# Moving a 20-step routing iteration into earlier stages, and counting ranks on TensorE instead of VectorE

## The edit

The descent is recorded as a list of its own, `c1s1`. It is fed at points in p2b (one per chunk) and b2 (one per value group and one per query/key group of four), a 28th part at each. What is left of the routing work is fed over 110 iterations of c2 instead of 72. The rank count compares in pieces of 512 columns, writes 0 or 1 as bf16 to one of four slots, and sums over partitions with a matmul against a column of ones in place of a VectorE reduction; the row of the second router then comes back to its partition by a DMA. The scratch row `u_rt` lies elsewhere.

```diff
+    ones_bc, _ = sq("ones_bc", [128, 16], BF16)
-    cscr = sat("cscr", [128, 2048], F32, BIG + 0)
+    cscr_bf = sat("cscr_bf", [128, 2048], BF16, BIG + 0)
-    u_rt = rowt("u_rt", 0, 0, 2, 2048, F32, BIG + 16384)
+    u_rt = rowt("u_rt", 0, 0, 2, 2048, F32, HT + 8192)
+    t32 = rowt("t32", 32, 0, 1, 2048, F32, BC1)
...
+    c1ord = {"vector": S["c1ov"], "scalar": S["c1os"], "gpsimd": S["c1og"]}
+    P.begin_stage(c1ord)
     P.do("gpsimd", lambda E: E.tensor_copy(rl_rt, s_rt), ...
     for it in range(20):
...
+    c1s1 = P.end_stage()
+    c1pts = [0]
+
+    def feed1():
+        c1pts[0] += 1
+        P.feed(c1s1, c1pts[0] / 28.0)
+
     for dc in range(8):
...
+        feed1()
     P.flush("p2b")
...
     for tt in range(16):
...
+        feed1()
     for fc in range(8):
...
+            if tc == 3:
+                feed1()
+    P.feed(c1s1, 1.0)
     P.flush("b2")
...
-    for c in range(16):
-        for r in range(2):
-            kb = cmpw if r == 0 else kbkv
-            P.do("vector", (lambda kb=kb, c=c, r=r: lambda E:
-                            E.tensor_scalar(cscr[:, :], kb[:, :],
-                                            kcol[:, 2 * c + r:2 * c + r + 1], None,
-                                            ALU.is_gt))(),
-                 waits=[(S["c1w"], S["c1w"].n), (S["c1s"], S["c1s"].n)],
-                 drain=True)
-            P.do("vector", (lambda c=c, r=r: lambda E:
-                            E.reduce_sum(rankc[:, 2 * c + r:2 * c + r + 1],
-                                         cscr[:, :], axis=AX.X))(),
-                 inc=S["c1x"], drain=True)
-    for c in range(16):
-        P.do("tensor", (lambda c=c: lambda E:
-                        E.transpose(pMISC[0:2, 0:128], rankc[:, 2 * c:2 * c + 2],
-                                    idf[:, :]))(),
-             waits=[(S["c1x"], S["c1x"].n), (S["c1w"], S["c1w"].n)],
-             inc=S["c1m"])
-        P.do("vector", (lambda c=c: lambda E:
-                        E.tensor_copy(rank_rt[:, 128 * c:128 * c + 128],
-                                      pMISC[0:2, 0:128]))(),
+    KBS, KCW = S["c1s"].n, S["c1w"].n
+    for tc in range(4):
+        for cp in range(16):
+            for r in range(2):
+                kb = cmpw if r == 0 else kbkv
+                slot = (cp % 2) * 2 + r
+                P.do("vector", (lambda kb=kb, cp=cp, r=r, tc=tc, slot=slot:
+                                lambda E:
+                                E.tensor_scalar(
+                                    cscr_bf[:, 512 * slot:512 * slot + 512],
+                                    kb[:, 512 * tc:512 * tc + 512],
+                                    kcol[:, 2 * cp + r:2 * cp + r + 1], None,
+                                    ALU.is_lt))(),
+                     waits=[(S["c1w"], KCW), (S["c1s"], KBS),
+                            (S["c1m"], max(0, S["c1m"].n - 3))],
+                     inc=S["c1v"], drain=True)
+                P.do("tensor", (lambda cp=cp, r=r, slot=slot: lambda E:
+                                E.matmul(pMISC[32 * r:32 * r + 1, 0:512],
+                                         ones_bc[:, 0:1],
+                                         cscr_bf[:, 512 * slot:512 * slot + 512],
+                                         start=(cp == 0), stop=(cp == 15),
+                                         skip_group_check=True))(),
+                     waits=[(S["c1v"], S["c1v"].n), (S["c1w"], S["c1w"].n)],
+                     inc=S["c1m"])
+        P.do("vector", (lambda tc=tc: lambda E:
+                        E.tensor_copy(rank_rt[0:1, 512 * tc:512 * tc + 512],
+                                      pMISC[0:1, 0:512]))(),
              waits=[(S["c1m"], S["c1m"].n)], inc=S["c1w"], drain=True)
+        P.do("vector", (lambda tc=tc: lambda E:
+                        E.tensor_copy(t32[:, 512 * tc:512 * tc + 512],
+                                      pMISC[32:33, 0:512]))(),
+             inc=S["c1w"], drain=True)
+    P.dma("gpsimd", rank_rt[1:2, :], t32[:, :],
+          waits=[(S["c1w"], S["c1w"].n)], inc=S["c1d"])
     P.do("vector", lambda E: E.tensor_add(rank_rt, rank_rt, zp_rt),
-         waits=[(S["c1w"], S["c1w"].n)], inc=S["c1v"], drain=True)
+         waits=[(S["c1w"], S["c1w"].n), (S["c1d"], S["c1d"].n)],
+         inc=S["c1v"], drain=True)
...
-        P.feed(c1stage, (it + 1) / 72.0)
+        P.feed(c1stage, (it + 1) / 110.0)
```

More of the change, by code:

```diff
@@ L375, in build @@
              "av", "rr", "rb", "oe", "fin",
-             "c1p", "c1v", "c1w", "c1s", "c1m", "c1x"]
+             "c1p", "c1v", "c1w", "c1s", "c1m", "c1x", "c1d"]
     names += ["o_vector", "o_scalar", "o_gpsimd",
@@ L382, in build @@
     TAPS = {}
+    PEND = set()
     def tap(nm, t):
@@ L388, in tap @@
         P.dma("sync", tdr, ap,
-              waits=[(s, s.n) for s in S.values() if s.n > 0], inc=S["fin"])
+              waits=[(s, s.n) for s in S.values()
+                     if s.n > 0 and s not in PEND], inc=S["fin"])
         for _e in ("tensor", "vector", "scalar", "gpsimd"):
@@ L407, in build @@
     P.dma("gpsimd", b2allb[:, :], dr["b2all"], inc=S["sgc"])
+    P.dma("gpsimd", ones_bc[:, :], dr["ones_f"][:, 0:16], inc=S["sgc"])
     SD_CONST = S["sdc"].n
@@ L679, in build @@
         cur_eps = max(cur_eps * 0.7, 0.03)
+    c1s1 = P.end_stage()
+    PEND.update(S[k] for k in ("c1p", "c1v", "c1w", "c1s", "c1m", "c1x", "c1d",
+                               "c1ov", "c1os", "c1og"))
+    c1pts = [0]
+    def feed1():
+        c1pts[0] += 1
+        P.feed(c1s1, c1pts[0] / 28.0)
+    for dc in range(8):
+        ld = xload(xs2[dc % 2][:, :], dc, [(S["vec"], max(0, S["vec"].n - 4))])
+        P.do("vector", (lambda d=dc: lambda E:
+                        E.tensor_sub(xlt[:, :], xs2[d % 2][:, :], mB[:, :]))(),
+             waits=ld + [(S["scl"], S["scl"].n)], inc=S["vec"], drain=True)
+        P.do("vector", lambda E: E.tensor_mul(xlt[:, :], xlt[:, :], rB[:, :]),
+             inc=S["vec"], drain=True)
+        P.do("vector", lambda E: E.tensor_mul(xlt[:, :], xlt[:, :], c1B[:, :]),
+             inc=S["vec"], drain=True)
+        P.do("vector", lambda E: E.tensor_add(xlt[:, :], xlt[:, :], c0B[:, :]),
+             inc=S["vec"], drain=True)
+        P.do("vector", (lambda d=dc: lambda E:
+                        E.tensor_scalar(ln2T[:, 2048 * d:2048 * d + 2048], xlt[:, :],
+                                        gam4[:, d:d + 1], gam4[:, 8 + d:8 + d + 1],
+                                        ALU.mult, ALU.add))(),
+             inc=S["vec"], drain=True)
+        feed1()
@@ new lines, in build, with mk, f @@
+    P.flush("p2b")
+    if "ln2T" in debug_taps:
+        tap("ln2T", ln2T)
+    P.dma("gpsimd", wvfull[:, :],
+          dr["wqkv"][:, 1024:1536].rearrange("(c p) f -> p c f", p=128),
+          inc=S["sgw"])
+    P.do("vector", lambda E: E.memset(lk[:, :], 0.0), inc=S["vec"], drain=True)
+    P.do("vector", lambda E: E.memset(vsh[:, :], 0.0), inc=S["vec"], drain=True)
+    vbar = S["vec"].n
+    sgv = S["sgw"].n
+    for tt in range(16):
+        def mk(tt=tt):
+            def f(E):
+                ins = None
+                for dc in range(8):
+                    ins = E.matmul(pch(tt % 2),
+                                   ln2T[:, 2048 * dc + 128 * tt:2048 * dc + 128 * tt + 128],
+                                   wvfull[:, 512 * dc:512 * dc + 512],
+                                   start=(dc == 0), stop=(dc == 7))
+                return ins
+            return f
+        P.do("tensor", mk(), waits=[(S["sgw"], sgv), (S["vec"], vbar),
+                                    (S["vec2"], max(0, S["vec2"].n - 1))],
+             inc=S["mm"])
+        P.do("vector", (lambda tt=tt: lambda E:
+                        E.tensor_copy(vsh[64:128, 512 * tt:512 * tt + 512],
+                                      pch(tt % 2)[0:64, :]))(),
+             waits=[(S["mm"], S["mm"].n)], inc=S["vec3"], drain=True)
+        P.do("vector", (lambda tt=tt: lambda E:
+                        E.tensor_copy(vsh[0:64, 512 * (tt + 1):512 * (tt + 1) + 512],
+                                      pch(tt % 2)[64:128, :]))(),
+             inc=S["vec2"], drain=True)
+        feed1()
@@ new lines, in build, with mk, f @@
+    for fc in range(8):
+        wsem = S[f"sgs{fc % 2}"]
+        P.dma("gpsimd", wst[fc % 2][:, :],
+              dr["wqkv"][:, 128 * fc:128 * fc + 128]
+              .rearrange("(c p) f -> p c f", p=128),
+              waits=[(S["mm2"], max(0, S["mm2"].n - 4)), (S["mm"], S["mm"].n)],
+              inc=wsem)
+        sgn = wsem.n
+        for tc in range(4):
+            k = 4 * fc + tc
+            def mk(fc=fc, tc=tc, k=k):
+                def f(E):
+                    ins = None
+                    for dc in range(8):
+                        ins = E.matmul(pch(k % 2),
+                                       wst[fc % 2][:, 128 * dc:128 * dc + 128],
+                                       ln2T[:, 2048 * dc + 512 * tc:
```

(69 more changed lines are left out.)

## The computation

```python
def _coor_descent(s, k):                    # s: one score per token, twice (q and kv)
    b = -s
    for _ in range(20):
        sb = (s + b) / cur
        a = cur * (logk - logsumexp(sb))
        b = -relu(s + a)
        cur = max(cur * 0.7, 0.03)
    return exp((s + a + b) / cur)
...
scores = _coor_descent(s, 1152)
sel_scores, sel_idx = top_k(scores, 1024)   # rank of each of 2048 scores
...
light_out = _light_attn(x, ...)             # LayerNorm, q/k/v products, windowed attention
idx_q, ... = _route(x, q_route_tok, 1024)
idx_kv, ... = _route(x, kv_route_tok, 1024)
heavy_out = _heavy_attn(rt_q, rt_kv, ...)
```

## Baseline

| what | value |
|---|---|
| time, median of 2 runs | 8581.8 us (8542.21 to 8621.39) |
| profiled execution, its own time | 8481.33 us |
| its span, slowest core | 8479.8 us |
| busy over the span: PE, DVE, ACT, POOL | 5425.4, 3320.3, 1408.7, 305.0 us |
| light attention's 128 score products (L759) | between 500 and 1600 us of the span |
| granted TensorE clock, 600 to 1600 us | 0.50 of full speed |

### Its profile

The page is one execution under the profiler, slowest core; times in us unless marked ns, Lnnn a source line. Parts: engine busy times, 40 slices in busy tenths (PEclk is TensorE's granted clock), DMA queues, the critical chain, the costliest instruction groups (busy, mean ns, idle before and its releaser), DMA issues.

```text
span 8479.8 us, 70928 instructions; the slowest of 8 cores (8410.2 to 8479.8 us)
## 1 busy us (share of the span) xinstructions
PE 5425.4 (64%) x21893; PEld 2078.2 (25%) x22208; DVE 3320.3 (39%) x5936; ACT 1408.7 (17%) x1824; POOL 305.0 (4%) x335
## 2 busy tenths in 40 slices
PE   5230212255555555550888888888988889888897
PEld 1010000023333333210332332323323223232232
DVE  2745464574444444325332333323333323233332
ACT  1012100002222222111111111111111111111111
POOL 0022000000000000000000000000000000000000
PEclk8565555575555555575997999989989989899888
DMA  2110000110000000102111121120111021111110
GB/s 92 45 10 0 0 0 1 44 12 1 1 1 1 1 1 1 36 15 28 19 31 16 16 31 16 31 31 16 31 16 31 16 31 23 24 23 23 20 27 40
DMA packets 149539, 169.20 MB, mean 20 GB/s; under 512 B 55972, under 2 KB 125092, under 8 KB 142772
## 3 DMA queue, kind: packets, MB, share of 16 engines
q0 software_dynamic: 140512, 111.61, 9.0%
q1 hardware_dynamic: 8660, 53.04, 1.8%
HBM read 267.67 MB, written 8.39 MB: 33 GB/s over the span
## 4 chain that ended last, share of the span: by engine, by line
PE 44%; DVE 4%; issue 3%; ACT 1%; DMA 1%; POOL 0%; DVEq 0%; another core or an unknown queue 0%; ACTq 0%; PEldq 0%; POOLq 0%
PE pSIM L1390 22%; PE pSIM L1464 12%; PE pSIM L1395 4%; PE pMISC L1351 2%; PE pMISC L1432 2%; DVE x L1487 1%; PE pSIM L1470 1%; ACT gtmp L1414 1%; DVE gtmp L1419 1%; DVE gTq L1425 1%; DMA b3ce<-b3c 1%; DVE u2sb L1443 0%; PE pSIM L1373 0%; DVE u3sb L1369 0%; DVE u1sb L1364 0%
## 5 line engine op out<-in xcount | busy, mean ns | idle before, releaser
L1464 PE MATMUL pSIM<-gTq,w2b 128*128 128x512 bf16 x4001 | 1189.4, 442 | 315.5 <-DVE gTq L1425 224.6
L1390 PE MATMUL pSIM<-xl2T,w1b 128*128 128x512 bf16 x3984 | 991.2, 391 | 31.1 <-DVE u3sb L1369 24.5
L1487 DVE SCALAR_TENSOR_TENSOR x<-pSIM,x 128x512 f32<-128x512 f32 x1024 | 708.3, 692 | 773.3 <-PE pSIM L1464 433.8
L1390 PE MATMUL pSIM<-xl2T,w3b 128*128 128x512 bf16 x4010 | 979.4, 385 | 4.6 <-issue 0.6
L1419 DVE TENSOR_TENSOR gtmp<-gtmp,gtmp 128x512 bf16<-128x512 bf16 x512 | 217.9, 426 | 1899.6 <-ACT gtmp L1414 1899.6
L1405 ACT ACTIVATE gtmp<-pSIM,b1ce 128x512 bf16<-128x512 f32 x512 | 351.7, 687 | 2966.7 <-PE pSIM L1395 2949.6
L1464 PEld LDWEIGHTS pSIM<-gTq,w2b 128*128 128x128 bf16 x4096 | 384.6, 108 | 1045.1 <-issue 865.6
L1018 PE MATMUL pT<-idbf,attnbf 128*128 128x128 bf16 x2048 | 259.1, 307 | 590.3 <-ACT attnbf L1002 565.3
L797 PE MATMUL pT<-idbf,lattnT 128*128 128x128 bf16 x128 | 33.9, 265 | 752.1 <-DVE lattnT L792 752.1
L1390 PEld LDWEIGHTS pSIM<-xl2T,w1b 128*128 128x128 bf16 x4096 | 365.0, 99 | 524.9 <-issue 195.5
L1390 PEld LDWEIGHTS pSIM<-xl2T,w3b 128*128 128x128 bf16 x4096 | 360.4, 98 | 491.1 <-issue 152.7
(11 more groups left out here) (263 smaller groups left out, 4807.0 us busy)
## 6 DMA issues: line engine op xcount, KB each, us to landing
w1b<-w1q POOLq DMA_DIRECT2D x32, 1024.0 KB, 10.7
w3b<-w3q POOLq DMA_DIRECT2D x32, 1024.0 KB, 14.8
w2b<-w2q POOLq DMA_DIRECT2D x32, 1024.0 KB, 17.2
xs<-xT SPq DMA_DIRECT2D x24, 1024.0 KB, 4.9
xc<-xT SPq DMA_DIRECT2D x16, 1024.0 KB, 5.1
out<-x SPq DMA_DIRECT2D x8, 1024.0 KB, 10.2
wst<-wqkv POOLq DMA_DIRECT2D x8, 256.0 KB, 4.3
cos<-cos SPq DMA_DIRECT2D x1, 1024.0 KB
```

The lines of the kernel that those rows point to most:

```text
L1390: E.matmul(pSIM[:, 512 * bank:512 * bank + 512], wb[:, 512 * dc + 128 * hc:512 * dc + 128 * hc + 128], xl2T[:, 2048 * dc + 512 * tc: 2048 ...
L1464: ins = E.matmul(pch(yb), w2b[par][:, 1024 * hc + 128 * dc: 1024 * hc + 128 * dc + 128], gTq[:, 512 * hc:512 * hc + 512], start=(hc == 0), ...
L1487: E.scalar_tensor_tensor(x1[:, 2048 * dc + 512 * tc: 2048 * dc + 512 * tc + 512], pch(yb), 1.0, x1[:, 2048 * dc + 512 * tc: 2048 * dc + 51 ...
```

## Timing with the edit

Run time went up by 0.54%.

The changed kernel took 8508.08 us (median of 37 runs, 8485.98 to 8683.13), the kernel before 8464.12 us (median of 36 runs) beside it. The ratio is 1.0054, with a 95% interval of 1.0038 to 1.0071: about 45 us slower. The two runs of before that were known ahead of the prediction (8581.8 us) lay 118 us above that median, so stages are compared here, and the total by its ratio. Some executions of either kernel run slower, with a lower granted clock on one die; the ratios leave them out, and the stages are read on cores at the usual clock.

The account below looks back on a forecast made before the run. VectorE's in-order queue was taken to set the pace in p2b, b2 and c2. c2 loses 195 us, p2b and b2 gain 215, rank count and slower feed add 10: +30 us, giving 8610 us, range 8510 to 8700.

Parts of the forecast that it names:

- starting time: Whole kernel: the +30 us was added to 8581.8 us, known from two runs of the kernel before.
- LayerNorm term: p2b: over 10 us of VectorE work per chunk, so mostly reductions and the exponential wait add, about 25 us.
- the rank count is even: c2: 73.1 us reductions, 41 comparisons, about 24 gaps saved; 63 quarter comparisons, 66 stall, 15 copies and DMA paid.
- the slower feed costs a little: c2: feeding the remaining routing work more slowly adds about 5 us.
- Light attention loses some 195 us.: c2: the descent's departure removes 168 us of reductions and waits, plus about 25 of small operations and slowed multiplication.
- The 16 value groups last as long as the chain, 140 us more.: b2: 31.3 us of TensorE work with 11.4 descent steps among it lasts about 170 us, 140 more.
- The first query/key groups wait for weight loads that stand behind the descent in GpSimd's queue, 50 us.: b2, first four query/key groups: next weight load queues behind descent work on GpSimd; about 50 us more, with some lost clock.
- the score product stands behind rank matmuls: c2: score products wait behind rank matmuls that wait for VectorE, 0.9 us in 73 iterations, 66 us.
- It would be faster if the score product's stall stayed hidden and the query/key groups overlapped the chain.: c2 and b2: 66 + 45 us less cost would give about 8500 us, still within 2%.

Follow-up runs that it names:

- the move alone: Descent fed in p2b and b2 as in the change, but old VectorE rank count fed over 72 iterations, against the kernel before: 8495.08 us, ratio 1.0020.

## Afterwards

### Why the prediction was right in its mechanism, and wrong in its starting time and its LayerNorm term

The prediction said: the change takes the 20 steps of the routing descent out of light attention (195 us) and pays 215 us for them in LayerNorm and the light projections, the rank count is even, the slower feed costs a little; +30 us, 8610 us within 8510 to 8700. The time rose, by 0.54% where 0.33% had been forecast (8610 over 8581.8). The way and the mechanism hold; two terms of the sum failed.

The first is where the sum starts. It was added to 8581.8 us, the median of two runs of the kernel before; 36 runs of it have a median of 8464.12 us, 118 us less. This alone put the measured 8508.08 us just under the range: the same +30 from 8464.12 gives 8494. The profiled execution's own time, 8481.33 us, stood in the table beside the two runs and was already 100 us lower. The second is the LayerNorm term, 25 us where 65.0 were measured (below).

**The main cause.** The descent costs more in its new places than it had cost in the old one. In light attention the 20 steps had cost 210.8 us, 10.5 us each (with the move alone light attention went from 1083.4 to 872.6 us). In the new places they cost 248 us, 12.4 us each; in the change it is 11.4 in LayerNorm, 12.3 among the value groups, about 15 among the query/key groups. That is 37.2 us of loss, and the rank count at its slower pace adds 12.4. With the steps taken out of the projections again and put back into light attention, the stages together fell from 1338.5 to 1301.6 us, of 1287.9 before the change.

One step is a serial chain over GpSimd, VectorE and ScalarE, 15.2 us long among the value groups. These groups had needed 37.4 us by themselves, 3.3 us for each of their 11.4 steps, so some 12 us of each step are added. That light attention pays less because its own VectorE work fills more of the chain's waits fits these numbers, but no run shows it. LayerNorm, where VectorE had been busy for 84.1 of 90.8 us, was not cheaper: its steps meet another obstacle there, told below.

- *"Light attention loses some 195 us."* The mechanism was right and the sum a little low: VectorE's reductions and the waits in front of them, plus a slowed multiplication; measured 210.8 us. The slowing is a mean of two kinds: of the 128 multiplications 119 took 0.29 us, and nine, which started while a long GpSimd instruction ran (eight times the descent's subtraction), took 1.88 to 4.58 us, each ending with it.
- *"The 16 value groups last as long as the chain, 140 us more."* Right: 37.4 us became 178.1, with a step every 15.2 us. With one matmul of eight left in each group the stretch still took 176.5 us, so neither TensorE's work nor its clock set it. The mean granted clock there fell from 0.91 to 0.60, a mix of the two levels, 1.2 and 2.4 GHz, as the groups came to stand behind idle times of up to 13.3 us; a matmul went from 379 to 631 ns and cost nothing that can be seen. With the subtraction on VectorE, which shortens the chain, the stretch fell to 154.4 us.
- *"The first query/key groups wait for weight loads that stand behind the descent in GpSimd's queue, 50 us."* Right in kind; measured 43.3 us. TensorE waited 70.1 us for weights there, 5.2 us before.
- *"In LayerNorm mostly the reductions themselves and the wait for the exponential add, about 25 us."* This is the step of the mechanism that failed: measured 65.0 us. Six maximum and six sum reductions take 27.2 us and their scaling 0.9, the waits for the exponential 13.3 us; that is 41.4 us, so the 25 us hold the reductions alone (two of 2.27 us in each of 5.7 steps are 26 us) and nothing for the wait that the prediction names. The rest, 22.5 us, was not in the sum at all: GpSimd's subtraction of 4.48 us and VectorE's additions with both operands in SBUF exclude each other, so five additions took 6.54 in place of 2.29 us (and one subtraction about 1.2 us more). The trace of the kernel before had shown such a collision in light attention, in the nine long multiplications; the prediction counted it as a gain there and did not ask what the subtraction would meet in LayerNorm. With the descent's subtraction on VectorE all additions took 2.29 us. The stage won only 5.1 us by it, since VectorE then had the 13.7 us of subtractions to do and waited 4.0 us in front of them. The Trainium skill's page "SBUF — State Buffer", section "Who interferes with whom", states this: a VectorE instruction with two SBUF inputs contends with a GpSimd instruction that reads SBUF, and the ports that the two engines share are an exclusive lock. The trace agrees, with 6.54 us against 2.29 + 4.48.
- *"The rank count gains nothing: the score product stands behind rank matmuls, 0.9 us in 73 iterations, 66 us; the slower feed adds 5."* Right: +10 us was forecast for both, 12.4 measured on top of the move, and the stall was 0.92 us in 74 iterations, 68.1 us. In all, the wait in front of the score step rose from 44.9 to 106.0 us. What the prediction did not say is that the pace decides: fed over 72 iterations in place of 110, the comparisons lie in 49 iterations and light attention took 867.2 instead of 885.0 us, less than the 872.6 us with the old rank count. The rank change alone, without the move, had its comparisons in 52 iterations and took 7.3 us off light attention.
- *"It would be faster if the score product's stall stayed hidden and the query/key groups overlapped the chain."* Neither came.

In sum: -195 + 215 + 10 was forecast, -211 + 249 + 12 measured on one core's stages. That the two sums lie only 20 us apart is partly luck: LayerNorm was 40 us dearer than forecast, and light attention's larger gain (16 us) and the cheaper query/key groups (7 us) made up for half of it.

### What to carry to other kernels

A serial chain that hops between engines does not become cheap by being moved to where its engines look idle: at each of its hops the instruction that waits blocks whatever stands behind it in that engine's queue. Price the chain by what it adds per step in the old place and in the new one (here 10.5 against 12.4 us), not by idle shares. Look at what the feed puts side by side in a queue: in LayerNorm the sum reduction waited 2.3 us or more for the exponential in the five steps where it stood right behind the scaling that releases it, and not at all in the one where a chunk of other work lay between. Take the time before a change from more than two runs. And when side work makes the main loop's next matmul wait, pack it into few iterations: here the stall was paid per iteration (some 0.9 us), not per rank matmul.

### What the runs showed of the hardware that had not been expected

- The exclusion of VectorE and GpSimd goes both ways and does not ask how small an instruction is: in LayerNorm GpSimd's subtraction on 2 x 1 elements took 1.89 us in five of six steps instead of 0.18, and ended with the VectorE subtraction of 2.29 us that had started before it. Where VectorE only reduced or copied out of PSUM, as among the value groups, the same operation took 0.18 us.
- A comparison of 128 x 2048 took 1.286 us and one of 128 x 512 with a bf16 result 0.486 us, so cutting it into quarters raises 1.29 us to 1.94; an estimate from these two is 0.22 us per instruction and 0.52 ns per column.
